# Decoder layer on one core: the first cross tile's output product and first context split moved into the last attention turn

## The chip, the cores and the metric

The program runs on one core of a Trainium2 chip, as one launch. The metric is the device time of an execution in microseconds (us); shorter is better. A core has five engines with a queue each: TensorE (PE; its weight loads are shown as PEld), VectorE (DVE), ScalarE (ACT), GpSimd (POOL) and SyncE (SP), which here only issues DMAs. Each queue runs in the order written. Engines wait for one another through semaphores (wait_ge and then_inc).

## The reference

Everything is float32. x has 2 batches of 1024 tokens of 256 numbers. The layer is

```python
x = x + self_attention(layernorm(x))            # 16 heads of 64, causal, scores / 8, times Wo, plus bo
x = x + cross_attention(ctx, layernorm(x))      # 16 heads of 16, 154 context rows, mask, times W_out, plus b_out
x = x + ffn(layernorm(x))                       # shared FFN 256-1024-256, plus the 2 best of 8 experts, weighted
```

Cross attention uses the context itself, cut in heads, as keys and values; there is no projection of it. A masked key gets -1e20 before the softmax.

## The kernel before

**Numbers.** Most operands of the matrix products are split in a high part (a rounded copy, mostly made by ACT) and a low part (the number minus its high part, mostly made by DVE or POOL).

**Stages.** Self attention goes in 16 turns (TURNS), one for each pair of heads and batch; it ends at about 684 us of the span. The cross stage goes over 16 tiles of 128 tokens and ends near 973 us. Routing and the FFN blocks follow.

**A turn** has 16 steps (STEPS), two heads times 8 tiles of 128 query rows, written in `turn` once for each engine. In step s PE computes the scores of step s+2 (L1447) and transposes the probabilities of step s (L1495). DVE takes the row maxima of step s+2 (L811), ACT exponentiates those scores (L1176). ACT copies the transposed probabilities as high part (L1184) and DVE subtracts for the low part (L820). Eight output units (`weigh_values` L1466, `lower_output` L1191, `take_output` L829) are spread over the steps; units 6 and 7 of a turn (UNIT_BEHIND) run in steps 0 and 1 of the next turn. Behind the last turn they run by themselves. The sums of a turn are inverted, turned by PE (L1474), copied (L1210), written to memory, read back spread over the rows (`spread_inverses`, L464 and L468), and POOL scales the turn's output with them (`scale_turn`, L665). SP then stores the output (L475).

**The last turn** computes no projections for a next one. It carries four preparations instead (`prepare` L1363 to L1372 on PE, `take_prepared` L1200 to L1204 on ACT; steps in PREP_AT): pieces 0 and 1 transpose the two batches' context into ctxT, piece 2 transposes W_out, piece 3 a bias.

**Between turns and tiles.** SP loads Wo (L497), then the first half of x again (L499; its buffer had served the turns), then the attention outputs and mask of tiles 0 and 1 (L490, L494), and, once the last turn is scaled and stored, the second half of x (L509) and the outputs of the tiles from 2 on, each after the product of the tile two before it.

**A cross tile** is one call of `cycle`, with four quarters q of four heads each; the calls are pipelined over tiles. In `cycle(tile)`, quarter 3 holds the output product of the tile two ahead on PE (L1588, 8 row blocks with Wo), its residual and layernorm sums on DVE (`residual`, L891 to L899) and POOL's power of -1/2 (L704). Quarter 0 holds the mask (L932) and normalising (L935) of the next tile on DVE, quarter 1 the transposes of its rows (L1545), their high part (L1278, ACT) and low part (L943, DVE). In quarters 2 and 3 PE computes the next tile's first energies (L1535, L1538) against ctx_hi and ctx_lo. Then come DVE's maxima and shift (L907, L909), ACT's exponentials (L1253, L1254), PE's transposes of them (L1597) and the weighting of values (L1613, L1617). The cycles start at tile -2, where only the product of tile 0 and what follows from it is real, and tile -1. The context is split in ctx_hi (`context_high`, L1258, ACT) and ctx_lo (`context_low`, L917, DVE), four head groups for each batch, in quarter 3 of cycle -2 for batch 0 and of cycle 0 for batch 1.

Of the kernel before, what the change touches and what calls it, by code (L numbers as in the profile page):

```python
# [63 lines left out]
def decoder_layer(nc, x, ctx, mask, wq, wk, wv, bq, bk, bv, wo, bo, w_out, b_out,  # L64
# [30 lines left out]
    with ExitStack() as stack:  # L95
# [92 lines left out]
        q_parts = [[region_r(S) for _ in range(2)] for _ in range(2)]  # L188
        k_hi = [[region_r(S) for _ in range(2)] for _ in range(2)]
        k_lo = [[region_r(S) for _ in range(2)] for _ in range(2)]  # L190
# [28 lines left out]
        ctx_hi, ctx_lo = region_r(NB, NQ, UH, K2), region_r(NB, NQ, UH, K2)  # L219
# [122 lines left out]
        PREP_AT = {2: 0, 6: 1, 10: 2, 14: 3}  # L342
        UNIT_OF = {s: i for i, s in enumerate((4, 5, 8, 9, 12, 13))}
        UNIT_BEHIND = {0: PV_UNITS - 2, 1: PV_UNITS - 1}
        INVERT_AT = 2

# [51 lines left out]
        def tiles(cycle, loop):  # L398
# [10 lines left out]
            peeled(-2, 2)  # L409
# [164 lines left out]
        def _(pool):  # L574
# [110 lines left out]
            pool.wait_ge(v_main_ready, 1)  # L685
            attention(turn, pool.Fori)
            scale_turn(TURNS - 1, 1)

            pool.wait_ge(lo_ready, TURNS * QK)
            pool.wait_ge(o_taken, TURNS * PV_UNITS + FREE)  # L690
            for u in range(2):
                step(pool.memset(pr[u], 0.0))
            pool.sem_inc(zeros_ready, 1)

            def cycle(tile, b, b_next):
# [6 lines left out]
                if ahead.real:  # L702
                    pool.wait_ge(var2_done, ahead.t + 1)
                    pool.tensor_tensor(ln2_r, ln2_var, power[:, 0:1], ALU.pow).then_inc(rstd2_done, 1)  # L704
# [22 lines left out]
        def _(v):  # L727
# [109 lines left out]
            def turn(p, b, next_turn, next_pair, behind):  # L837
# [5 lines left out]
                for s in range(STEPS):  # L843
# [9 lines left out]
                    if next_turn and s in SLOT_OF:  # L853
                        value_parts(it + 1, 1 - b, (SLOTS if behind else FIRST_SLOTS)[SLOT_OF[s]])
                    if not behind and s in TILE_OF:
                        stage1_tile(TILE_OF[s])
# [8 lines left out]

            @contextmanager
# [5 lines left out]
            attention(turn, counted_loop)  # L872
            invert_sums(TURNS - 1, 1)
            for n in UNIT_BEHIND.values():
                take_output(TURNS - 1, 1, n)


# [22 lines left out]

            def shift(tile, q):
# [12 lines left out]
            def context_low(b):  # L914
                for h in range(UH):
                    v.wait_ge(ctx_hi_ready, b * UH + h + 1)
                    v.scalar_tensor_tensor(ctx_lo[:, b, :, h, :], ctxT[:, b, :, :], in_head[:, h:h + 1],  # L917
                                           ctx_hi[:, b, :, h, :].bitcast(F32), ALU.mult, ALU.subtract).then_inc(ctx_ready, 1)

            def cycle(tile, b, b_next):  # L920
                before, last, near, ahead = tile + -2, tile + -1, tile + 1, tile + 2
                for q in range(NQ):
                    if q == 3 and tile.j is None and tile.n in (-2, 0):
                        context_low((tile.n + 2) // 2)
# [31 lines left out]
                    elif q == 3:  # L956
# [3 lines left out]
                        if ahead.real:  # L960
                            v.wait_ge(y_done, ahead.t + 1)
                            after(v, xn2_turned, ahead.t)
                            if ahead.j is None and ahead.n % TB == 0:
                                v.wait_ge(x_again[ahead.n // TB], 16)
                            residual(ahead.t, acc[1][:, 0:D], bo_b[:], y_taken, xn2, ln2_sum, ln_sq, ln2_var,
                                     between=(lambda: cross_output(tile)) if tile.real else None).then_inc(var2_done, 1)
                        elif tile.real:
                            cross_output(tile)

            @contextmanager  # L970
            def counted_tiles(first, end):
# [3 lines left out]
                step.end(end - first)  # L975
            v.wait_ge(rows_in, 64)
            v.wait_ge(ctxT_copied, PREP)
            tiles(cycle, counted_tiles)


# [145 lines left out]
        def _(act):  # L1126
# [79 lines left out]

            def inverse_rows(it, b):
# [4 lines left out]
            def turn(p, b, next_turn, next_pair, behind):  # L1212
                it = p * NB + b
                for s in range(STEPS):
# [13 lines left out]
                    if not behind and s in TILE_OF:  # L1228
                        stage1_tile(TILE_OF[s])
                    if not next_turn and s in PREP_AT:  # L1230
# [25 lines left out]
            def context_high(b):  # L1256
# [455 lines left out]
```

## Time and profile before

| | us |
|---|---|
| Median of 3 runs | 1374.37 (1374.12 to 1375.56) |
| Profiled execution, its own time | 1377.55 |
| Its span | 1375.9 |
| PE busy | 1270.4 (92%) |
| DVE busy | 1035.9 (75%) |
| ACT busy | 853.5 (62%) |
| POOL busy | 501.8 (36%) |

The span runs from the first to the last instruction of the profiled execution, and all times of rows count from its start. Busy times are sums over the engine's instructions; the rest of the span the engine waited. The profile also tells the clock that PE was granted, as a share of 2.4 GHz, and for a wait which engine ended it.

### The profile page before, as it was taken

What the parts mean: (1) busy time and instruction counts of PE and PEld (TensorE: products, weight loads), DVE (VectorE), ACT (ScalarE), POOL (GpSimd) and SP (SyncE); (2) the same over time, 40 slices, a digit from 0 to 9 for tenths busy, and PEclk for the clock granted to TensorE, in tenths of its full rate; (3) what the DMA queues carried; (4) which work ended last, traced back from release to release, by engine and by line L of the source; (5) the groups of instructions that cost most, each with busy time, mean ns of one, the idle gap of its engine ahead of it and who ended that gap; (6) DMA issues with size and microseconds to landing.
All of it is one profiled execution on the core that took longest, in us unless ns stands there. A gap on an engine that the chain in (4) does not pass through costs nothing.

```text
span 1375.9 us, 28623 instructions
## 1 busy us (share of the span) xinstructions
PE 1270.4 (92%) x9118; PEld 1142.5 (83%) x9118; DVE 1035.9 (75%) x2124; ACT 853.5 (62%) x1950; POOL 501.8 (36%) x537
## 2 busy tenths in 40 slices
PE   4799999999999999999879999999497999999997
PEld 3688888888888888888758888888497999999997
DVE  6677777677778777777757777777655888888878
ACT  3577777777778777777734445444334666666651
POOL 4446776666667766665011100001170000000035
PEclk9799999999999999999989999999598999999999
DMA  6301111011101001110431111100525776767745
GB/s 188 104 16 28 32 33 25 31 42 31 37 20 42 17 29 42 31 32 17 131 96 46 54 44 46 43 25 12 168 100 196 220 214 217 219 217 226 221 139 146
DMA packets 120267, 122.99 MB, mean 89 GB/s; under 512 B 20482, under 2 KB 109078, under 8 KB 120086
## 3 DMA queue, kind: packets, MB, share of 16 engines
q1 hardware_dynamic: 116374, 111.81, 26.6%
q0 software_dynamic: 3840, 10.49, 2.4%
q8 instruction: 30, 0.49, 0.2%
q14 instruction: 23, 0.19, 0.0%
HBM read 93.31 MB, written 28.97 MB: 89 GB/s over the span
## 4 chain that ended last, share of the span: by engine, by line
PE 76%; DVE 9%; ACT 7%; issue 3%; POOL 3%; DMA 1%; DVEq 0%; ACTq 0%; SPq 0%; POOLq 0%
PE acc L1650 11%; PE sc L1636 11%; PE acc L1466 11%; PE acc L1394 8%; PE sc L1447 8%; PE tp L1495 8%; PE acc L1588 4%; PE acc L1617 3%; POOL x_sorted L715 2%; PE sc L1535 2%; ACT arena L1176 2%; PE tp L1597 2%; ACT arena_r L1184 1%; DVE arena_r L820 1%; PE sc L1538 1%
## 5 line engine op out<-in xcount | busy, mean ns | idle before, releaser
L811 DVE TENSOR_REDUCE arena<-sc 128x1 f32<-128x128 f32 (+7 forms) x256 | 192.0, 750 | 74.3 <-PE sc L1450 74.3
L820 DVE TENSOR_TENSOR arena_r<-tp,arena_r 128x512 fp32r<-128x512 f32 (+3 forms) x384 | 201.4, 552 | 44.3 <-ACT arena_r L1184 39.0
L1176 ACT ACTIVATE arena<-sc,arena 128x128 f32<-128x128 f32 (+7 forms) x256 | 190.4, 744 | 24.2 <-DVE arena L811 24.2
L1314 ACT ACTIVATE arena<-sc,b1T 128x256 f32<-128x256 f32 x248 | 104.3, 472 | 156.2 <-PE sc L1636 143.2
L1184 ACT ACTIVATE arena_r<-tp 128x512 fp32r<-128x512 f32 (+3 forms) x384 | 176.6, 492 | 37.9 <-PE tp L1495 31.4
L1447 PE MATMUL sc<-arena_r 128*128 128x512 f32 (+3 forms) x768 | 194.7, 362 | 2.1 <-ACT arena L1176 2.1
L1650 PE MATMUL acc<-arena_r 128*128 128x256 f32 x1488 | 189.5, 288 | 5.6 <-DVE arena_r L1051 5.6
L1650 PEld LDWEIGHTS acc<-arena_r 128*128 128x128 f32 x1488 | 184.6, 196 | 5.8 <-issue 5.8
L1495 PE MATMUL tp<-ident,arena 128*128 128x128 f32 x1152 | 177.4, 280 | 12.9 <-DVE arena_r L820 12.9
L1466 PE MATMUL acc<-arena_r 128*128 128x256 f32 (+1 forms) x1280 | 176.8, 285 | 13.2 <-DVE arena_r L820 8.0
L1466 PEld LDWEIGHTS acc<-arena_r 128*128 128x128 f32 x1280 | 161.7, 191 | 17.4 <-DVE arena_r L820 9.3
L656 POOL TENSOR_TENSOR arena_r<-wo_sb,arena_r 64x512 fp32r<-64x512 f32 x120 | 154.4, 1286 | 8.3
L1447 PEld LDWEIGHTS sc<-arena_r 128*128 128x128 f32 x768 | 133.6, 192 | 21.8 <-ACT arena L1176 2.5
L641 POOL CAST arena_r<-wo_sb 64x512 fp32r<-64x512 f32 x120 | 73.3, 611 | 186.1 <-ACT wo_sb L1148 169.4
L1495 PEld LDWEIGHTS tp<-ident,arena 128*128 128x128 f32 x1152 | 123.6, 141 | 20.1 <-DVE arena_r L820 15.8
L1636 PE MATMUL sc<-arena_r 128*128 128x256 f32 x1104 | 136.2, 283 | 0.0
L1636 PEld LDWEIGHTS sc<-arena_r 128*128 128x128 f32 x1104 | 134.1, 192 | 0.0
L1394 PE MATMUL acc<-xT_hi,arena_r 128*128 128x512 f32 x384 | 117.6, 429 | 7.2 <-DVE xT_lo L754 4.6
L722 POOL DMA_INDIRECT context<-y_sorted,dest x16 | 16.1, 1008 | 296.0 <-DMA y_sorted<-arena 291.4
L1191 ACT ACTIVATE arena<-acc 64x256 f32<-64x256 f32 x128 | 48.5, 379 | 69.5 <-PE acc L1466 67.2
L1051 DVE TENSOR_TENSOR arena_r<-arena,arena_r 128x512 fp32r<-128x512 f32 x124 | 86.3, 696 | 4.3
L829 DVE TENSOR_TENSOR x_sb<-acc,arena 64x256 f32<-64x256 f32 x128 | 53.9, 421 | 44.1 <-ACT arena L1191 40.9
(200 smaller groups left out, 2332.4 us busy)
## 6 DMA issues: line engine op xcount, KB each, us to landing
arena<-in_L_ffn_exp_w_dram SPq DMA_DIRECT2D x23, 1024.0 KB, 5.5
arena<-in_L_ffn_exp_w_dram SPq DMA_DIRECT2D x46, 512.0 KB, 3.8
x_sb<-row_inverses SPq DMA_DIRECT2D x32, 256.0 KB, 3.9
attention_out<-x_sb SPq DMA_DIRECT2D x16, 512.0 KB, 2.7
arena<-attention_out SPq DMA_DIRECT2D x16, 512.0 KB, 4.0
x_sorted<-zero_rows SPq DMA_DIRECT2D x46, 128.0 KB, 2.0
arena<-x_sorted SPq DMA_DIRECT2D x23, 256.0 KB, 3.6
y_sorted<-arena SPq DMA_DIRECT2D x23, 256.0 KB, 5.3
```

The source lines that it names most:

```text
L656: i = pool.tensor_tensor(lo[h][other[h], at], new[own[h], :], hi[h][own[h], at].bitcast(F32), ALU.subtract)
L811: v.tensor_reduce(neg_max[:, s % 2:s % 2 + 1], sc[:, (s % 2) * 1024:(s % 2) * 1024 + n], AX.X, ALU.max, negate=True).then_inc(max_done, 1)
L820: v.tensor_tensor(probT_lo[h][:, t0:t0 + m, at], tp[k][:, 0:m * P].rearrange("p (a b) -> p a b", b=P), probT_hi[h][:, t0:t0 + m, at].bitca ...
L1176: act.activation(prob[s % 2][:, 0:n], sc[:, (s % 2) * 1024:(s % 2) * 1024 + n], ACT.Exp, bias=neg_max[:, s % 2:s % 2 + 1], accum_out=row_s ...
L1184: act.activation(probT_hi[h][:, t0:t0 + m, i % 2 * P:(i % 2 + 1) * P], tp[k][:, 0:m * P].rearrange("p (a b) -> p a b", b=P), ACT.Copy).the ...
L1314: y = act.activation(h_raw[k % 2][:, i, :], sc[:, k * 512 + i * BLK:k * 512 + (i + 1) * BLK], ACT.Gelu, bias=b1T[:, ds(first_bias + 2 * k ...
L1394: mm = pe.matmul(bank[:], w[:, kind, c, :], x[:, c, tokens], start=(i == 0), stop=(i == len(terms) - 1))
L1447: pe.matmul(sc[:, at + n0:at + n0 + w], q_parts[b][h][:, i * P:(i + 1) * P], k[b][h][:, n0:n0 + w], start=(r == 0), stop=(r == 1 and not l ...
L1466: mm = pe.matmul(acc[0][:, cols], v_parts[b][:, r, h * P:(h + 1) * P], part[h][:, r, cols], start=(r == 0 and part is probT_hi), stop=(r = ...
L1495: tr = pe.transpose(tp[k][:, r * P:(r + 1) * P], prob[h][:, (t0 + r) * P:(t0 + r + 1) * P], ident[:])
L1636: mm = pe.matmul(sc[:, k * BLK:(k + 1) * BLK], w[:, c, at], x(c), start=(i == 0), stop=(i == len(terms) - 1))
L1650: mm = pe.matmul(acc[tt][:, 0:D], h[:, k, rows], w[:, k, :], start=(k == 0 and i == 0), stop=(k == FJ - 1 and i == 2))
```

## The change

- The output product of tile 0 (16 matrix instructions, L1588) leaves cycle -2. It is now the function `outputs_product`, called with a quarter of its row blocks in each of the steps 12 to 15 of the last turn. Before the first part PE waits for the four preparations and for Wo.
- The preparations move from steps 2, 6, 10, 14 to steps 0, 3, 6, 9.
- The split of batch 0's context leaves cycle -2: a head group each in steps 1, 4, 7, 10 of the last turn, on ACT behind the step's exponential and on DVE behind the step's low part. To have free memory for it, the score parts of a batch now lie together, and so do a batch's ctx_hi and ctx_lo.
- DVE does tile 0's residual (`first_residual`) between the take_output of units 6 and 7 behind the last turn. POOL does the power for it ahead of the last turn's scaling, and clears the buffers pr between the two.
- Cycle -2 is gone; the cycles start at tile -1.

```diff
-        q_parts = [[region_r(S) for _ in range(2)] for _ in range(2)]
-        k_hi = [[region_r(S) for _ in range(2)] for _ in range(2)]
-        k_lo = [[region_r(S) for _ in range(2)] for _ in range(2)]
+        score_parts = [[[region_r(S) for _ in range(2)] for _ in range(3)] for _ in range(NB)]
+        q_parts, k_hi, k_lo = [[of_batch[i] for of_batch in score_parts] for i in range(3)]
...
-        ctx_hi, ctx_lo = region_r(NB, NQ, UH, K2), region_r(NB, NQ, UH, K2)
+        ctx_hi, ctx_lo = [None] * NB, [None] * NB
+        for b in range(NB):
+            ctx_hi[b], ctx_lo[b] = region_r(NQ, UH, K2), region_r(NQ, UH, K2)
+            assert b > 0 or place_r[0] <= scores_at + 6 * S
...
-        PREP_AT = {2: 0, 6: 1, 10: 2, 14: 3}
+        PREP_AT = {0: 0, 3: 1, 6: 2, 9: 3}
...
+        CONTEXT_AT = {1 + 3 * h: h for h in range(UH)}
+        Y_FROM = STEPS - 4
...
-            peeled(-2, 2)
+            peeled(-1, 2)
...
+            def inverse_deviation_2(tile):
+
+                pool.wait_ge(var2_done, tile.t + 1)
+                pool.tensor_tensor(ln2_r, ln2_var, power[:, 0:1], ALU.pow).then_inc(rstd2_done, 1)
             attention(turn, pool.Fori)
-            scale_turn(TURNS - 1, 1)
-
-            pool.wait_ge(lo_ready, TURNS * QK)
-            pool.wait_ge(o_taken, TURNS * PV_UNITS + FREE)
+            inverse_deviation_2(Tile(None, 0))
             for u in range(2):
                 step(pool.memset(pr[u], 0.0))
             pool.sem_inc(zeros_ready, 1)
+            scale_turn(TURNS - 1, 1)
...
+                    if not next_turn and s in CONTEXT_AT:
+                        context_low(0, CONTEXT_AT[s])
...
+            def context_low(b, h):
+                v.wait_ge(ctxT_copied, b + 1)
+                v.wait_ge(ctx_hi_ready, b * UH + h + 1)
+                v.scalar_tensor_tensor(ctx_lo[b][:, :, h, :], ctxT[:, b, :, :], in_head[:, h:h + 1],
+                                       ctx_hi[b][:, :, h, :].bitcast(F32), ALU.mult, ALU.subtract).then_inc(ctx_ready, 1)
...
+            def first_residual(tile, between):
+
+                v.wait_ge(y_done, tile.t + 1)
+                after(v, xn2_turned, tile.t)
+                if tile.j is None and tile.n % TB == 0:
+                    v.wait_ge(x_again[tile.n // TB], 16)
+                residual(tile.t, acc[1][:, 0:D], bo_b[:], y_taken, xn2, ln2_sum, ln_sq, ln2_var, between=between
+                         ).then_inc(var2_done, 1)
...
+            attention(turn, counted_loop)
+            invert_sums(TURNS - 1, 1)
+            take_output(TURNS - 1, 1, UNIT_BEHIND[0])
             v.wait_ge(rows_in, 64)
             v.wait_ge(ctxT_copied, PREP)
+            first_residual(Tile(None, 0), None)
+            take_output(TURNS - 1, 1, UNIT_BEHIND[1])
             tiles(cycle, counted_tiles)
...
+            def context_high(b, h):
+                act.activation(ctx_hi[b][:, :, h, :], ctxT[:, b, :, :], ACT.Copy, scale=in_head[:, h:h + 1]
+                               ).then_inc(ctx_hi_ready, 1)
...
+                    if not next_turn and s in CONTEXT_AT:
+                        if s == min(CONTEXT_AT):
+                            act.wait_ge(lo_ready, TURNS * QK)
+                            act.wait_ge(ctxT_copied, 1)
+                        context_high(0, CONTEXT_AT[s])
...
+                    if not next_turn and s >= Y_FROM:
+                        if s == Y_FROM:
+                            pe.wait_ge(ctxT_copied, PREP)
+                            pe.wait_ge(w_in, 32)
+                        outputs_product(Tile(None, 0), range((s - Y_FROM) * J // 4, (s - Y_FROM + 1) * J // 4))
+
+            def outputs_product(tile, rows=range(J)):
+
+                if rows[0] == 0:
+                    pe.wait_ge(o_staged[tile.odd], tile.half * 16 + 16)
+                for r in rows:
+                    mm = pe.matmul(acc[1][:, 0:D], oT[tile.odd][:, r, :], wo_sb[:, r, :], start=(r == 0), stop=(r == J - 1))
+                if rows[-1] == J - 1:
+                    mm.then_inc(y_done, 1)
```

## Rows read from the trace of the kernel before

**Rows 1.** Page, part 1: each engine's busy time, share of the span, instructions.

```profile
PE 1270.4 (92%) x9118; PEld 1142.5 (83%) x9118; DVE 1035.9 (75%) x2124; ACT 853.5 (62%) x1950; POOL 501.8 (36%) x537
```

**Rows 2.** Windows of 1 us: length, engines' busy time (x), PEclk, DMA share, GB/s.

```profile
674.00:675.00 1.00, 0.16 (x2) 0.19 (x3) 1.00 (x2) 1.00 (x2) 0.00 (x0) 1.00 0.06 15
...
692.00:693.00 1.00, 0.00 (x0) 0.00 (x0) 0.00 (x0) 0.00 (x0) 1.00 (x1) 0.88 0.00 0
...
703.00:704.00 1.00, 1.00 (x6) 0.90 (x5) 0.00 (x0) 0.66 (x2) 0.00 (x0) 1.00 0.00 0
...
962.00:963.00 1.00, 1.00 (x9) 1.00 (x8) 0.42 (x1) 0.13 (x1) 0.00 (x0) 0.71 0.27 94
```

**Rows 3.** Timeline, last turn to tile 0: start, us, engine, line, operation [idle before <-releaser].

```profile
680.90 2.11 PE L1466 MATMUL acc<-arena_r 128*128 128x256 f32 x16 [0.92 <-DVE x_sb L829]
...
683.46 0.43 DVE L829 TENSOR_TENSOR x_sb<-acc,arena 64x256 f32<-64x256 f32 x1 [2.61 <-ACT arena L1191]
...
684.38 3.69 PE L1588 MATMUL acc<-wo_sb,arena 128*128 128x256 f32 x16
684.52 2.89 ACT L1258 ACTIVATE arena_r<-context,in_head 128x616 fp32r<-128x616 f32 x4
...
685.46 3.17 DVE L917 SCALAR_TENSOR_TENSOR arena_r<-context,in_head,arena_r 128x616 fp32r<-128x616 f32 x4 [1.56 <-ACT arena_r L1258]
...
688.66 0.42 DVE L891 TENSOR_TENSOR x_sb<-acc,x_sb 128x256 f32<-128x256 f32 x1
...
690.71 0.23 DVE L932 TENSOR_SCALAR arena<-arena 128x154 bf16<-128x154 int32 x1
690.87 2.34 POOL L665 TENSOR_TENSOR x_sb<-x_sb 128x1024 f32<-128x1024 f32 x1 [30.43 <-DMA x_sb<-row_inverses]
...
694.08 0.55 POOL L704 TENSOR_TENSOR arena<-arena,power 128x1 f32<-128x1 f32 x1 [0.18 <-POOL arena L692]
...
695.08 0.69 PE L1545 MATMUL tp<-ident,arena 128*128 128x128 f32 x2 [7.01 <-DVE arena L935]
...
696.65 0.40 SPq L490 DMA_DIRECT2D arena<-attention_out  x1
...
697.51 0.88 PE L1535 MATMUL sc<-arena_r 128*128 128x308 f32 x2 [1.75 <-DVE arena_r L943]
...
705.38 0.60 PE L1597 MATMUL tp<-ident,arena 128*128 128x128 f32 x4
...
716.80 3.62 PE L1588 MATMUL acc<-wo_sb,arena 128*128 128x256 f32 x16
```

**Rows 4.** Timeline inside the last turn: steps 1 and 2, 10 and 11, and 15.

```profile
647.20 0.38 ACT L1191 ACTIVATE arena<-acc 64x256 f32<-64x256 f32 x1 [1.90 <-PE acc L1466]
...
648.31 0.30 PE L1363 MATMUL acc<-ident,arena 128*128 128x128 f32 x1
...
649.14 0.62 PE L1447 MATMUL sc<-arena_r 128*128 128x384 f32 x2
...
649.59 1.71 ACT L1200 ACTIVATE context<-acc 64x308 f32<-64x308 f32 x4
...
665.74 1.01 ACT L1176 ACTIVATE arena<-sc,arena 128x896 f32<-128x896 f32 x1
...
666.55 1.08 DVE L811 TENSOR_REDUCE arena<-sc 128x1 f32<-128x896 f32 x1
...
667.95 1.05 ACT L1176 ACTIVATE arena<-sc,arena 128x896 f32<-128x896 f32 x1
...
676.97 1.17 PE L1495 MATMUL tp<-ident,arena 128*128 128x128 f32 x8 [1.00 <-DVE arena_r L820]
```

**Rows 5.** Timeline of a cross tile in full flow, at the full clock.

```profile
925.35 0.38 PE L1545 MATMUL tp<-ident,arena 128*128 128x128 f32 x2
...
928.16 0.55 PE L1535 MATMUL sc<-arena_r 128*128 128x308 f32 x2
...
928.59 0.55 PE L1535 MATMUL sc<-arena_r 128*128 128x308 f32 x2
```

More of the change, by code:

```diff
@@ L702, in cycle @@
                 if ahead.real:
-                    pool.wait_ge(var2_done, ahead.t + 1)
-                    pool.tensor_tensor(ln2_r, ln2_var, power[:, 0:1], ALU.pow).then_inc(rstd2_done, 1)
+                    inverse_deviation_2(ahead)
                 if last.real:
@@ L871, in counted_loop @@
                 step.end(end - first)
[L872 to L875, printed above, removed]
             def x_tile(t):
@@ L912, in shift @@
                 i.then_inc(shifted_done, 1)
[L914 to L918, printed above, removed]
             def cycle(tile, b, b_next):
@@ L922, in cycle @@
                 for q in range(NQ):
-                    if q == 3 and tile.j is None and tile.n in (-2, 0):
-                        context_low((tile.n + 2) // 2)
+                    if q == 3 and tile.j is None and tile.n == 0:
+                        for h in range(UH):
+                            context_low(1, h)
                     of_unit = tile if q < 2 else near
@@ L960, in cycle @@
                         if ahead.real:
[L961 to L966, printed above, removed]
+                            first_residual(ahead, (lambda: cross_output(tile)) if tile.real else None)
                         elif tile.real:
@@ L1254, in cross_exp @@
                 act.activation(pr[u][:, :, 0:KR], energy[u][:, :, P:K2], ACT.Exp, scale=CD ** -0.5).then_inc(cexp_done, 1)
-            def context_high(b):
-                for h in range(UH):
-                    act.activation(ctx_hi[:, b, :, h, :], ctxT[:, b, :, :], ACT.Copy, scale=in_head[:, h:h + 1]
-                                   ).then_inc(ctx_hi_ready, 1)
             def cycle(tile, b, b_next):
@@ L1264, in cycle @@
                 for q in range(NQ):
-                    if q == 3 and tile.j is None and tile.n in (-2, 0):
-                        context_high((tile.n + 2) // 2)
+                    if q == 3 and tile.j is None and tile.n == 0:
+                        for h in range(UH):
+                            context_high(1, h)
                     if tile.real:
@@ L1522, in _ @@
             pe.wait_ge(v_main_ready, 1)
-            pe.wait_ge(w_in, 32)
             pe.wait_ge(rest_in, 16 * UH * NB)
@@ L1535, in energies @@
                         pe.matmul(bank, xn2_parts[tile.odd][:, q // 2, q % 2, :],
-                                  keys[:, b, q, 2 * a:2 * a + 2, :].rearrange("p h k -> p (h k)"),
+                                  keys[b][:, q, 2 * a:2 * a + 2, :].rearrange("p h k -> p (h k)"),
                                   start=(part == 0), stop=False)
@@ L1581, in besides @@
                     if ahead.real:
-                        pe.wait_ge(o_staged[ahead.odd], ahead.half * 16 + 16)
                         if last.real:
@@ L1586, in besides @@
                             pe.wait_ge(y_taken, near.t + 1)
-                        for r in range(J):
-                            mm = pe.matmul(acc[1][:, 0:D], oT[ahead.odd][:, r, :], wo_sb[:, r, :], start=(r == 0), stop=(r == J - 1))
-                        mm.then_inc(y_done, 1)
+                        outputs_product(ahead)
             def cycle(tile, b, b_next):
```

## The prediction

> **What bounds the kernel now.** I read the page first: TensorE (PE) is busy 92% of the span [rows 1], so time can be had only where PE stands still or runs at its lower clock. The busy shares by slice have a hole between the last attention turn and the first cross tile, so I next took that stretch in steps of 1 us and then the timeline. There PE's clock is at half level (1.2 GHz) from 692.8 us to 703 us, with nothing running for microseconds before [rows 2].
>
> The timeline says why [rows 3]. After the last output unit (L1466 at 680.90, taken by VectorE's L829 at 683.46) PE multiplies the first tile's output product (L1588, 3.69 us from 684.38), then stands still for 7.01 us until it may turn the normalised rows (L1545 at 695.08). It waits for VectorE, VectorE for GpSimd's L704 at 694.08, and L704 needs the residual of tile 0 (L891 at 688.66 to L932 at 690.71). But the residual is done at 690.7; L704 runs 3.4 us later, because in GpSimd's queue the last turn's scaling L665 stands ahead of it, which idled 30.43 us for its DMA and ends at 693.2. So two things are in series that need not be: product plus residual behind the last output unit, and the power behind the scaling. My end point is the first transpose of cross tile 0 (L1597 at 705.38) [rows 3]; behind it the code is the same.
>
> **What it removes.** In the new order the product is done in the last turn's steps 12 to 15, the context split of batch 0 in steps 1, 4, 7, 10. The residual stands between the two last L829: VectorE idles 2.61 us there, and the residual lasts 690.71 - 688.66 = 2.05 us plus handoff [rows 3], so that wait hides it. The power (0.55 us) is ahead of the scaling and runs beside the last L829 (0.43 us). Counted without any change of the turn itself: L829 ends at 683.89; mask product 0.23; normalising with handoffs, from L704's end 694.63 to L1545 at 695.08, 0.45; L1545 starts at 684.6. From there to the first energies (L1535 at 697.51) took 2.43 us, less 0.31 because the two transposes take 0.38 at the full clock against 0.69 [rows 3, 5]: 686.7. Two quarters of energies, 4 x 0.43 = 1.72 us, by the spacing 928.16 to 928.59 [rows 5], and tile 1's product 3.69: L1597 at 692.1. Against 705.38 that is 13.25 us earlier.
>
> **What it adds: the turn gets longer.** The last turn has no projections, and its engines work in a ring: ScalarE's exponential (L1176) of step s+2 waits for VectorE's maximum (L811), that for PE's scores. The added instructions sit in the queues of that ring.
>
> Context split, four times: 0.72 us of ScalarE (2.89/4) and 0.79 us of VectorE (3.17/4) [rows 3]. VectorE's half waits for ScalarE's half, which stands behind the exponential; the next row maximum is queued behind VectorE's half, and the next exponential waits for it. Around step 10: exponential 0.99 + 0.72 + 0.79 + maximum 1.08 + 0.14 for handoffs = 3.7 us from one exponential to the next, against 667.95 - 665.74 = 2.2 now [rows 4]: +1.5. By their own widths the other three come to +1.5, +1.5 and +1.4. Together 5.9.
>
> Preparations, moved from steps 2, 6, 10, 14 to 0, 3, 6, 9: PE's transposes of a context piece take 649.14 - 648.31 = 0.83, ScalarE's four copies 1.71 us [rows 4]. Piece 0 now falls in the 1.90 us that ScalarE idles ahead of L1191 at 647.20 [rows 4]; I charge 0.55 of PE's part and take back 1.7 at step 2. Piece 1 costs 1.6 at step 3 and gives back 1.2 at step 6, where the small piece 2 comes. Together -0.8.
>
> Product, in four parts of 3.69/4 = 0.92 us. Parts 2 and 3 lie in waits of PE for the probability split (1.00 us idle ahead of L1495 at 676.97) [rows 4]: nothing, but 0.9 each without that cover. Part 1 stands ahead of the last scores, part 4 ahead of output unit 6, both on the path: +1.8.
>
> Knock-on, where output unit and row maximum meet out of step: +0.9, an estimate from following the three queues step by step with these durations. The turn is longer by 5.9 - 0.8 + 1.8 + 0.9 = 7.8 us. Both ends: if the ring hides all of the split but ScalarE's own 4 x 0.72 and half of the product, 2.9 - 0.8 + 0.9 = 3.0. It can't be less, as these instructions can't overlap in one queue. If each split costs the whole 3.6 us of its period, 14.4 - 0.8 + 1.8 = 15.4. I stay at 7.8, since each term follows from queue order.
>
> Waits added: at step 12 PE waits for the staged outputs of tile 0. The inverses that start their DMA chain leave ScalarE some 2.1 us later than now (the first split is ahead of them). All of those loads were in at 674.x, where the DMA share is 0.06 [rows 2], so this load is in by 676 at the latest, and step 12's product comes at 675.9: no wait. Edits with no price: the memory split of context and score parts, and the memset of the remainder buffers, ahead of a scaling that waits for its DMA anyway.
>
> **Sum.** 13.25 - 7.8 = 5.4 us. The profiled execution has a span of 1375.9 us and took 1377.55, 3.2 above the median of 1374.37; the change comes out at 1372.1 for that execution and 1369.0 for the median.
>
> **Rivals.**
> Clock falls all the same (1371.4). From the last unit to the energies PE has some 3.7 us with only three transposes in it. For a fall: the clock also fell at 962.x while PE's row is busy, in cross work of transposes and narrow products [rows 2]. Against: it held for some 4.7 us of full idleness from 688.1 to 692.8 [rows 2, 3]. From energies to L1597 takes 705.38 - 697.51 = 7.87 us at the low clock, 5.41 at full: up to 2.5 us of the gain goes.
> The Trainium skill (TensorE: Matmul & The Clock Gate, Part 4: PE-mode transpose) says that transposes don't count as busy for the clock as other matmuls do. By that rule the three transposes don't guard the gap, the clock falls, and 1371.4 is the result; the fall at 962.x agrees.
>
> The ring hides the split (1364 to 1366.5). For it: ScalarE idles before L1191. Against: the rows at step 10 show the exponential following its maximum and the copies with hardly a gap. At a turn 3.0 longer the gain is 10.2: 1364.1.
>
> The load of tile 2's outputs is late (1370 to 1373). Its issue (696.65) follows the last scaling's store, which shifts with the turn; it is in by 703 [rows 2, 3], so by 710.8 with 7.8 added. Tile 2's product, at 716.80 now, comes at 711.4: 0.6 us to spare, and each us beyond is lost in full, since the rest of tile 0 is queued behind it on PE.
>
> The turn eats it (slower, 1376.5). In the four split steps VectorE waits inside its queue for ScalarE, so no maximum, output unit or probability split moves meanwhile, and PE stops two steps on. If each costs its whole 3.6 us period, the turn is 15.4 longer, 2.1 slower in all. It decides above a lengthening of 13.25 us. Against: the same rows give 1.5 per split.
>
> **Numbers.** A change within 0.2% (2.7 us) can't be told from none here. Forecast 0.42; clock falls 0.27; ring hides 0.13; late load 0.08; turn eats it 0.10. Faster by over 0.2% (under 1371.6): 0.42 + 0.13 + half of the clock case (0.14) + a third of the late load (0.03) = 0.72. Within: the rest of those two, 0.18, and half of the last, 0.05. Slower, under a heavier ring than the one priced: 0.05. Range 1365.5 to 1373.8: it leaves out the turn case and the far end of the hidden one, some 0.16.
>
> **What would show it.** L1588's first instances inside the turn, four groups of 0.92 us; L1258 and the context half of VectorE four times between exponentials, the gap of the pair around step 10 at about 3.7 us; unit 6 some 7.8 us after its place now (677.9); L891 for tile 0 between the two last L829; the power before the last L665; the wait ahead of L1545 under 1 us; first energies at 694.5, L1597 at 700; PE's clock row full through 690 to 705 (half: the clock rival); no wait at tile 2's product. I am wrong in the main term if the turn grows by under 4 or over 12 us, and wrong throughout if L1597 is not earlier.

## The result, and the profile after

The changed kernel takes 1371.01 us (median of 8 runs), the kernel before 1374.88 in the runs beside it: a ratio of 0.9972, 95% interval 0.9961 to 0.9983. That is 3.9 us or 0.28% less; forecast were 5.4. The profiled execution took 1371.41 us with a span of 1369.8.

The page, part 1 (busy us, share, instructions) and the row of PE's clock in tenths of full speed over 40 slices:

```profile
PE 1270.5 (93%) x9118; PEld 1142.8 (83%) x9118; DVE 1036.5 (76%) x2124; ACT 853.8 (62%) x1950; POOL 499.7 (36%) x537
...
PEclk9899999999999999999999999999699999999999
```

The work is nearly the same: the busy times differ by 0.1% or less, GpSimd's by 0.4% [rows 1]. What changed is waiting.

Timeline from the last output units to tile 0 (start, us, engine, line), the lines that answer to [rows 3]. L1482 is the output unit, L834 its taking, L1535 the product, L898 the residual, L669 the scaling, L693 the power, L1574 the row transposes, L1564 the energies, L1623 the transposes of tile 0:

```profile
681.99 1.03 PE L1535 MATMUL acc<-wo_sb,arena 128*128 128x256 f32 x4
...
682.67 2.20 PE L1482 MATMUL acc<-arena_r 128*128 128x256 f32 x16
...
685.66 0.41 DVE L898 TENSOR_TENSOR x_sb<-acc,x_sb 128x256 f32<-128x256 f32 x1
...
687.85 0.55 POOL L693 TENSOR_TENSOR arena<-arena,power 128x1 f32<-128x1 f32 x1 [28.68 <-DVE arena L906]
...
688.34 0.43 DVE L834 TENSOR_TENSOR x_sb<-acc,arena 64x256 f32<-64x256 f32 x1 [0.58 <-ACT arena L1202]
...
689.45 0.41 PE L1574 MATMUL tp<-ident,arena 128*128 128x128 f32 x2 [0.27 <-DVE arena L946]
...
691.67 0.88 PE L1564 MATMUL sc<-arena_r 128*128 128x308 f32 x2 [1.81 <-DVE arena_r L954]
...
695.75 2.36 POOL L669 TENSOR_TENSOR x_sb<-x_sb 128x1024 f32<-128x1024 f32 x1 [6.94 <-DMA x_sb<-row_inverses]
...
699.41 0.60 PE L1623 MATMUL tp<-ident,arena 128*128 128x128 f32 x4
```

The wait of 7.01 us ahead of the row transposes [rows 3] is 0.27 us now; residual and power stand where they were to stand, and tile 0's transposes come at 699.41 instead of 705.38. But the first energies take 0.88 us a pair, which is the low clock. Windows of 1 us of the same run (length, busy PE, PEld, DVE, ACT, POOL, granted clock, DMA share, GB/s):

```profile
659.00:660.00 1.00, 0.91 (x3) 0.74 (x4) 0.45 (x1) 1.00 (x4) 0.17 (x1) 0.68 0.00 0
...
690.00:691.00 1.00, 0.00 (x0) 0.00 (x0) 0.24 (x1) 0.71 (x2) 0.00 (x0) 0.54 0.03 8
...
697.00:698.00 1.00, 1.00 (x6) 0.87 (x6) 0.00 (x0) 0.81 (x2) 1.00 (x1) 1.00 0.00 0
...
720.00:721.00 1.00, 1.00 (x10) 0.91 (x10) 0.63 (x3) 0.75 (x3) 0.00 (x0) 0.90 0.00 0
```

The clock falls to 1.2 GHz three times: inside the last turn at 659.4 (for 3.4 us), in the gap at 690.1 (until 697), and in tile 1 at 720.8 (3.4 us). Before there was one fall here, 692.8 to 703 [rows 2].

Where the clock falls differs even between executions with the same code. Kernel e5 below is the changed kernel up to the last output unit, and in its profiled execution the clock stays full through the whole turn (window, busy times, granted clock):

```profile
640.00:690.00 50.00, 41.48 (x289) 34.72 (x288) 35.88 (x69) 34.49 (x84) 3.15 (x4) 1.00 0.31 90
```

Its turn is as long as the changed kernel's, 50.0 us, so the fall inside the turn cost nothing that can be seen.

For all kernels of this study, one profiled execution each, the same stretches in us. "Turn" is from the last projection transposes of the turn before to the start of the last output's taking on VectorE; then on to the row transposes, to the first energies, to tile 0's first probability transposes, and from these to the last logits of the cross stage.

| kernel | turn | to rows | to energies | to tile 0 | to last logits | ratio to before, 95% interval |
|---|---|---|---|---|---|---|
| before | 43.7 | 11.6 | 2.4 | 7.9 | 268.1 | |
| changed | 50.0 | 1.2 | 2.2 | 7.7 | 269.0 | 0.9972 (0.9961, 0.9983) |
| e1 preparations alone | 42.6 | 11.8 | 2.4 | 8.0 | 268.2 | 0.9993 (0.9984, 1.0002) |
| e2 split behind the turn | 48.0 | 5.7 | 2.5 | 7.0 | 270.9 | 0.9980 (0.9971, 0.9989) |
| e3 product behind the turn | 48.4 | 7.7 | 2.4 | 7.4 | 270.6 | 1.0007 (0.9998, 1.0016) |
| e4 power behind the scaling | 49.9 | 11.2 | 2.5 | 6.8 | 271.0 | 1.0047 (1.0033, 1.0061) |
| e5 gap of PE filled | 50.0 | 1.1 | 2.2 | 5.3 | 273.0 | 0.9962 (0.9948, 0.9975) |
| e6 VectorE's split a step later | 51.5 | 1.1 | 2.2 | 6.9 | 270.8 | 0.9971 (0.9960, 0.9982) |
| e7 product in one piece | 51.7 | 1.1 | 2.2 | 8.1 | 268.2 | 0.9980 (0.9970, 0.9989) |
| e8 split on GpSimd | 48.4 | 1.1 | 2.2 | 6.9 | 268.1 | 0.9964 (0.9949, 0.9980) |
| e9 e8, product later | 42.6 | 1.1 | 2.3 | 6.9 | 267.9 | 0.9915 (0.9902, 0.9929) |
| e10 e9, batch 1's split on GpSimd too | 43.9 | 1.1 | 2.2 | 8.1 | 267.5 | 0.9896 (0.9879, 0.9914) |
| e11 e10, gap filled | 43.9 | 1.2 | 2.2 | 5.2 | 273.4 | 0.9913 (0.9899, 0.9926) |
| e12 e2, product later | 42.6 | 5.7 | 2.5 | 8.1 | 268.2 | 0.9953 (0.9939, 0.9966) |

The profiled executions are not all typical of their kernels: those of e2, e5, e10 and e11 were the slowest of theirs (1375.65, 1374.40, 1364.43 and 1366.89 us), that of e9 the fastest (1359.32). The turn hardly feels this (changed, e4 and e5 have the same code in it and 49.9 to 50.0 us), the last stretch can.

The changed kernel by this table: the turn +6.3, the three stretches to tile 0 together -10.8, the rest of the cross stage +0.9: -3.6, against 3.9 for the medians (2.3 to 5.4 by the interval). Of the 5.97 us at tile 0's transposes, 1.5 had been won ahead of the last turn in this one pair of executions (a clock fall less near the start) and are not the change's.

### The profile page after: what moved, and what is told of

It is laid out like the page before. It is cut to its first block, busy times and chain, and to the rows that moved or that the text cites. A ratio compares the mean times of both kernels' runs of the same rounds, so it can differ in the third digit from the quotient of the medians.

```text
span 1369.8 us, 28627 instructions
## 1 busy us (share of the span) xinstructions
PE 1270.5 (93%) x9118; PEld 1142.8 (83%) x9118; DVE 1036.5 (76%) x2124; ACT 853.8 (62%) x1950; POOL 499.7 (36%) x537
## 4 chain that ended last, share of the span: by engine, by line
PE 76%; DVE 9%; ACT 7%; issue 3%; POOL 3%; DMA 1%; DVEq 0%; ACTq 0%; SPq 0%; POOLq 0%
PE acc L1676 11%; PE sc L1662 11%; PE acc L1482 11%; PE acc L1410 8%; PE sc L1463 8%; PE tp L1511 8%; PE acc L1535 4%; PE acc L1643 3%; PE sc L1564 2%; POOL x_sorted L720 2%; ACT arena L1187 2%; PE tp L1623 2%; ACT arena_r L1195 2%; DVE arena_r L825 1%; PE sc L1567 1%
## 5 line engine op out<-in xcount | busy, mean ns | idle before, releaser
L1195 ACT ACTIVATE arena_r<-tp 128x512 fp32r<-128x512 f32 (+3 forms) x384 | 176.6, 492 | 37.8 <-PE tp L1511 31.8
L1482 PE MATMUL acc<-arena_r 128*128 128x256 f32 (+1 forms) x1280 | 177.2, 285 | 13.9 <-DVE arena_r L825 8.0
L1482 PEld LDWEIGHTS acc<-arena_r 128*128 128x128 f32 x1280 | 162.1, 191 | 18.0 <-DVE arena_r L825 9.3
L834 DVE TENSOR_TENSOR x_sb<-acc,arena 64x256 f32<-64x256 f32 x128 | 53.9, 421 | 43.7 <-ACT arena L1202 40.6
```

The source lines that it names most:

```text
L1195: act.activation(probT_hi[h][:, t0:t0 + m, i % 2 * P:(i % 2 + 1) * P], tp[k][:, 0:m * P].rearrange("p (a b) -> p a b", b=P), ACT.Copy).the ...
L1482: mm = pe.matmul(acc[0][:, cols], v_parts[b][:, r, h * P:(h + 1) * P], part[h][:, r, cols], start=(r == 0 and part is probT_hi), stop=(r = ...
```

## The experiments

**The four edits, one at a time.**

e1, the kernel before with

```diff
-        PREP_AT = {2: 0, 6: 1, 10: 2, 14: 3}
+        PREP_AT = {0: 0, 3: 1, 6: 2, 9: 3}
```

> The kernel before with one edit: the preparations in steps 0, 3, 6, 9 instead of 2, 6, 10, 14. My reading of the two traces: between the exponentials of the last turn this move gives +0.2, -1.75, +1.6, -1.3 us, so the turn gets about 1.2 us shorter and the time with it: 1373.7. Rival: the move is worth nothing by itself, the copies of ScalarE only change places, and the 1.2 us belong to the other edits: 1374.9.

Measured 1374.15 us against 1375.36, a ratio whose interval includes 1; the turn is 1.1 us shorter. The size is the theory's, but the time alone couldn't have told it. The exponentials of the last turn follow each other after 3.25, 1.08, 0.99, 3.08, 1.59, 1.51, 1.74, 2.31, 2.29, 2.18, 2.07, 3.21, 3.21 us here (steps 2 to 15, from their starts in the timeline). This row is the measure for what follows.

e2, the changed kernel with the split out of the turn:

```diff
-                    if not next_turn and s in CONTEXT_AT:
-                        context_low(0, CONTEXT_AT[s])
...
             first_residual(Tile(None, 0), None)
             take_output(TURNS - 1, 1, UNIT_BEHIND[1])
+            for h in range(UH):
+                context_low(0, h)
```

and the same for ScalarE's part, behind `inverse_rows`.

> The changed kernel with batch 0's context split taken out of the turn and put behind it (ScalarE's four pieces behind the inverse rows, VectorE's four behind its last output unit). Theory: the four pieces cost the ring 6.6 us, so the turn from its first output unit to unit 6 shrinks from 42.1 to 35.5 us; behind it, 0.7 + 3.2 us more before the rows are normalised. Net -2.7: 1368.3. Rival: the turn is long because of product and preparations, the split is nearly hidden in it: turn 41, net +3: 1374.

Measured 1372.53 us. The turn, by the table, lost only 2.0 us instead of the 6.6 of the theory. But the rival isn't true either: the exponentials follow each other as in e1 to 0.02 us, down to the last pair, where it takes 7.74 us instead of 3.21. The timeline of e2 at step 12 (L1532 is the product, L1460 the scores):

```profile
671.21 1.10 PE L1532 MATMUL acc<-wo_sb,arena 128*128 128x256 f32 x4 [1.89 <-DMA arena<-attention_out]
671.96 1.86 PE L1460 MATMUL sc<-arena_r 128*128 128x512 f32 x4
...
674.00 1.23 DVE L816 TENSOR_REDUCE arena<-sc 128x1 f32<-128x1024 f32 x1 [3.18 <-PE sc L1463]
```

PE stands 1.89 us for the DMA of tile 0's attention outputs, with the last scores queued behind the wait; then its clock has fallen, and those scores take 1.86 us for 1.2. In the changed kernel the splits delay PE so much that the load is there first. So the cost of one edit hid the wait of another. Of the 4.5 us that the last pair is longer, 0.6 are part 1's own (the changed kernel has 3.84 there without a wait); the other 3.9 are the wait and the low clock behind it.

e3, product and residual behind the turn:

```diff
             turn_inverses(TURNS - 1, 1)
+            pe.wait_ge(ctxT_copied, PREP)
+            pe.wait_ge(w_in, 32)
+            outputs_product(Tile(None, 0))
...
-            first_residual(Tile(None, 0), None)
             take_output(TURNS - 1, 1, UNIT_BEHIND[1])
+            first_residual(Tile(None, 0), None)
```

> The changed kernel with tile 0's product behind the turn's inverses, as before, and its residual behind the last output unit; the power stays ahead of the last scaling. Theory: the turn shrinks by 0.8 to 1.4 us (parts 1 and 4), product and residual come back in series for about 7.1 us, and PE's clock stays full, which gives back 2.4: 1374.5. Rival: the product's place alone carries the gain and the turn does not shrink: 1378.

Measured 1375.95 us, no gain over the kernel before. The turn is 1.6 us shorter than the changed one's, slightly over the theory. The stretch to the rows grows by 6.5. Its timeline shows product and residual in series (L1530, L898, then the rows L1572):

```profile
687.60 3.69 PE L1530 MATMUL acc<-wo_sb,arena 128*128 128x256 f32 x16
...
691.33 0.42 DVE L898 TENSOR_TENSOR x_sb<-acc,x_sb 128x256 f32<-128x256 f32 x1 [4.00 <-PE acc L1530]
...
694.61 0.62 PE L1572 MATMUL tp<-ident,arena 128*128 128x128 f32 x2 [3.32 <-DVE arena L946]
```

The clock fell all the same, at 694.7, right behind the 3.32 us of idleness ahead of the rows, so the 2.4 us that the theory gave back for it did not come. Against e1, e3 has the split in the turn and no product: 48.4 - 42.6 = 5.8 us for the four splits. The product and the residual cost 1.6 us in the turn and save 6.5 behind it.

e4, the power behind the scaling:

```diff
+            scale_turn(TURNS - 1, 1)
             inverse_deviation_2(Tile(None, 0))
             for u in range(2):
                 step(pool.memset(pr[u], 0.0))
             pool.sem_inc(zeros_ready, 1)
-            scale_turn(TURNS - 1, 1)
```

> The changed kernel with GpSimd's power and the clearing of the remainder buffers behind the last turn's scaling, as before. Theory: this order is binding: the scaling ends at 698.1 us, the rows of tile 0 are normalised at about 698.9 instead of 689.0, and the time rises by about 9.5 to 1380.5, above the kernel before. Rival: the residual was what held the rows, the order at GpSimd costs under 1 us: 1371.

Measured 1382.25 us, slower than the kernel before, with an interval wholly above 1. The clearing of the buffers moved too, but it stands behind the power, and it is the power that the rows wait for: one instruction of 0.55 us at the wrong place of GpSimd's queue costs more than the whole change brings. Timeline of e4:

```profile
697.01 2.34 POOL L669 TENSOR_TENSOR x_sb<-x_sb 128x1024 f32<-128x1024 f32 x1 [36.53 <-DMA x_sb<-row_inverses]
699.53 0.55 POOL L693 TENSOR_TENSOR arena<-arena,power 128x1 f32<-128x1 f32 x1 [0.18 <-POOL x_sb L669]
...
700.61 0.66 PE L1574 MATMUL tp<-ident,arena 128*128 128x128 f32 x2 [10.35 <-DVE arena L946]
```

**The clock in the gap.** e5, the changed kernel with products that nobody reads:

```diff
+            def idle_products(n):
+                for _ in range(n):
+                    pe.matmul(sc[:, 1536:1792], xT_hi[:, 0, 0:P], xT_hi[:, 0, 0:2 * P], start=True, stop=True)
...
+            idle_products(6)
             turn_inverses(TURNS - 1, 1)
...
                         turn_rows(xn2).then_inc(xn2_turned, 1)
+                        if tile.j is None and tile.n == -1:
+                            idle_products(12)
```

> The changed kernel with products that nobody reads in the gap of PE: 6 of 256 columns behind output unit 7 and 12 behind the turned rows of tile 0, into score banks that are free then. Theory: the lower clock from 690.4 to 697 us costs 2.4 us of the gain; with the gap filled the clock holds, from the first energies to tile 0's first transposes takes 5.4 instead of 7.7 us, and the time is 1368.6 less or more 0.3 for what the extra products themselves delay. Rival: the clock falls for all that, or the extra products cost as much as they give: 1371 to 1372.

Measured 1369.30 us, ratio 0.9962, whose interval overlaps the changed kernel's. The local part came as computed: from energies to tile 0 takes 5.3 us, with the clock full. Then it fell in tile 0 instead, for 10.2 us. Windows of 2 us of e5:

```profile
696.00:698.00 2.00, 2.00 (x11) 1.77 (x10) 1.43 (x3) 1.26 (x3) 0.04 (x1) 1.00 0.05 9
...
706.00:708.00 2.00, 2.00 (x13) 1.65 (x13) 0.48 (x2) 1.03 (x3) 0.00 (x0) 0.66 1.05 357
708.00:710.00 2.00, 1.63 (x8) 1.19 (x7) 1.48 (x3) 0.28 (x1) 0.00 (x0) 0.50 1.17 303
```

The stretch to the last logits is 273.0 us instead of 269.0. But this execution took 1374.40 us; the other four took 1369.01 to 1369.73, with mean granted clocks of 0.973 to 0.976 against its 0.972, close to the theory's 1368.6. So in the one execution that can be looked into, the fall was moved on into cross work and took the gain back. That it does so as a rule is not shown, and neither is a gain in the time.

**What the split costs in the ring.** e6, VectorE's part one step later:

```diff
-                    if not next_turn and s in CONTEXT_AT:
-                        context_low(0, CONTEXT_AT[s])
+                    if not next_turn and s - 1 in CONTEXT_AT:
+                        context_low(0, CONTEXT_AT[s - 1])
```

> The changed kernel with VectorE's part of the context split one step later (steps 2, 5, 8, 11), so that it never waits in VectorE's queue for ScalarE's part of the same step. Theory: what costs is the order ScalarE's part, VectorE's part, row maximum, exponential in series; now one of the two parts lies beside the other chain, and each split costs about 0.8 instead of 1.6 us: turn 39 instead of 42.1, time 1367.8. Rival: the 0.79 us of VectorE and 0.72 us of ScalarE are paid wherever they stand: turn 42, time 1371.

Measured 1371.79 us; the turn became 1.5 us longer, not 3 shorter. By the starts of the exponentials the first piece does get cheaper: over the two gaps that it touches it adds 1.19 us to e1 (1.66 in the changed kernel). The second begins so too, with 0.69 in the gap with ScalarE's half (the changed kernel has 1.48 there). But VectorE's half of it now meets the scaling of GpSimd, and the gap with that half is 3.97 us, 1.51 in e1. Timeline of e6:

```profile
655.52 2.37 POOL L669 TENSOR_TENSOR x_sb<-x_sb 128x1024 f32<-128x1024 f32 x1 [18.60 <-DMA x_sb<-row_inverses]
...
655.95 2.59 DVE L876 SCALAR_TENSOR_TENSOR arena_r<-context,in_head,arena_r 128x616 fp32r<-128x616 f32 x1
...
658.47 0.81 DVE L816 TENSOR_REDUCE arena<-sc 128x1 f32<-128x640 f32 x1
```

Elsewhere this operation takes 0.86 us; here 2.59, ending 0.65 us after the scaling does. PE then waits 2.7 us, and in this wait, at 659.6, its clock falls for 6.8 us. The Trainium skill (SBUF — State Buffer, Who interferes with whom) says that a VectorE operation with two inputs from SBUF contends with a GpSimd operation that reads SBUF, and that the later of the two is fully blocked. The rows agree: 0.65 of its 0.86 us lie behind the end of the scaling. So this run doesn't settle what the order alone is worth; it shows what an edit's new neighbours can cost.

e7, the product in one piece:

```diff
-                    if not next_turn and s >= Y_FROM:
-                        if s == Y_FROM:
-                            pe.wait_ge(ctxT_copied, PREP)
-                            pe.wait_ge(w_in, 32)
-                        outputs_product(Tile(None, 0), range((s - Y_FROM) * J // 4, (s - Y_FROM + 1) * J // 4))
+                    if not next_turn and s == STEPS - 1:
+                        pe.wait_ge(ctxT_copied, PREP)
+                        pe.wait_ge(w_in, 32)
+                        outputs_product(Tile(None, 0))
```

> The changed kernel with the product of tile 0 in one piece behind step 15's transposes, not in four parts. Theory: parts 2 and 3 lose the waits that hide them (+1.8), part 1's delay of some 0.6 before the last scores is gone: turn and time 1.2 to 1.5 longer, 1372.4. Rival: the parts cost on PE wherever they stand, so one piece costs the same: 1371.

The turn is 1.7 us longer than the changed one's, a little over the theory's 1.2 to 1.5, so cutting the product in parts is worth that much. Measured 1371.57 us, ratio 0.9980; against the changed kernel's 0.9972 the intervals overlap, so the time neither confirms nor denies it.

e8, the split on GpSimd:

```diff
+            def context_parts(h):
...
+                hi, lo = ctx_hi[0][:, :, h, :], ctx_lo[0][:, :, h, :]
+                pool.tensor_scalar(hi, ctxT[:, 0, :, :], in_head[:, h:h + 1], None, ALU.mult).then_inc(ctx_hi_ready, 1)
+                pool.wait_ge(ctx_hi_ready, h + 1)
+                step(pool.tensor_tensor(lo, ctxT[:, 0, :, :], hi.bitcast(F32), ALU.subtract))
+                pool.tensor_scalar(lo, lo.bitcast(F32), in_head[:, h:h + 1], None, ALU.mult).then_inc(ctx_ready, 1)
```

> The changed kernel with the context split of batch 0 wholly on GpSimd, in steps 1, 4, 10 and 12 of the last turn, three operations a piece (multiply by the head's mask, subtract, multiply), where GpSimd idled for 20 and 28 us. Theory: GpSimd is no part of the ring, so the 6.6 us of the split go: turn 35.5, time 1364.5. Rival: GpSimd's operations slow VectorE's or come too late (the pieces take over 3 us each and the scaling behind them starts late): turn 40 and more, 1369 and more.

Measured 1370.66 us. The exponentials are back at e1's pace to 0.02 us each, so the split is out of the ring. A piece takes 5.2 us of GpSimd. But the turn stops at 48.4, as in e2, and for the same reason: the last gap is 8.09 us, and PE waits for the load. Timeline of e8 (L692 to L695 are a piece, L1542 the product):

```profile
645.75 1.84 POOL L692 TENSOR_SCALAR arena_r<-context,in_head 128x616 fp32r<-128x616 f32 x1 [8.93 <-ACT context L1223]
647.67 1.39 POOL L694 TENSOR_TENSOR arena_r<-context,arena_r 128x616 fp32r<-128x616 f32 x1
649.16 1.82 POOL L695 TENSOR_SCALAR arena_r<-arena_r,in_head 128x616 fp32r<-128x616 f32 x1
...
670.31 1.43 PE L1542 MATMUL acc<-wo_sb,arena 128*128 128x256 f32 x4 [2.20 <-DMA arena<-attention_out]
```

**The late load.** e12 is e2, and e9 is e8, both with the product later:

```diff
-                    if not next_turn and s >= Y_FROM:
-                        if s == Y_FROM:
+                    if not next_turn and s in (STEPS - 3, STEPS - 2):
+                        if s == STEPS - 3:
                             pe.wait_ge(ctxT_copied, PREP)
                             pe.wait_ge(w_in, 32)
-                        outputs_product(Tile(None, 0), range((s - Y_FROM) * J // 4, (s - Y_FROM + 1) * J // 4))
+                        outputs_product(Tile(None, 0), range(0, 3) if s == STEPS - 3 else range(3, 6))
...
-            for n in UNIT_BEHIND.values():
-                weigh_values(TURNS - 1, 1, n)
+            weigh_values(TURNS - 1, 1, UNIT_BEHIND[0])
+            outputs_product(Tile(None, 0), range(6, J))
+            weigh_values(TURNS - 1, 1, UNIT_BEHIND[1])
```

> The kernel with batch 0's split behind the turn on ScalarE and VectorE, and the product later as above; nothing on GpSimd. One edit against the run with the split behind. Theory of the late load: the turn falls from 48.0 to 43.6 us, and the time by 4.4, to 1368. Rival, the product's own cost on PE: turn 47 and more, 1372.

> The kernel with batch 0's split on GpSimd, and the product later: three row blocks in step 13, three in step 14, two between output units 6 and 7. Theory: in that kernel, and in the one with the split behind the turn, PE stood 1.9 to 2.2 us at step 12 for the DMA of tile 0's attention outputs, its clock fell, and the next scores came late: the turn stopped at 48 us though the split was out of it. With the product behind the load's arrival (670.3 us) the turn is that of the moved preparations, 42.6, plus about 1 for the parts: 43.6, and the time 1365.5. Rival: the product's own 3.7 us on PE, not the load, make the turn 48: then it stays over 47 and the time at 1370.

e12: 1368.36 us. e9: 1363.38 us. In both the turn is 42.6 us, that of e1, which has no product in it at all, so the parts cost nothing at these places. e12 differs from e2 by this edit alone, and its turn is 5.4 us shorter. 4.5 of them are in the last gap between exponentials, which held the wait (3.9) and part 1 (0.6); the other 0.9 are behind it, where part 4 had stood ahead of output unit 6. So theory and rival each have a share, and the load has the larger one. Timeline of e9 (L1542 the product, L1489 the output units):

```profile
669.73 1.46 PE L1542 MATMUL acc<-wo_sb,arena 128*128 128x256 f32 x6
...
671.97 1.46 PE L1542 MATMUL acc<-wo_sb,arena 128*128 128x256 f32 x6
...
674.12 2.10 PE L1489 MATMUL acc<-arena_r 128*128 128x256 f32 x16
...
676.05 1.08 PE L1542 MATMUL acc<-wo_sb,arena 128*128 128x256 f32 x4
```

None of the three waits for the load. The last stands where PE idles anyway for the taking of unit 6. e9 is faster than both kernels beyond any interval here: 11.8 us below the 1375.22 of the runs beside it.

e12 also prices the split's move. In the turn, on ScalarE and VectorE, the split costs 5.8 us; behind the turn it costs 4.5 (5.7 us to the rows instead of 1.2). So the move of the split into the turn was a loss by itself, and e12, without it and with the product better placed, is faster than the changed kernel: a ratio of 0.9953 (up to 0.9966) against 0.9972 (from 0.9961). As these intervals still touch, the time makes this likely and not certain.

**Two steps further.** e10 gives batch 1's split to GpSimd too, e11 also fills the gap as e5 did:

```diff
-                    if q == 3 and tile.j is None and tile.n == 0:
-                        for h in range(UH):
-                            context_low(1, h)
...
+                if tile.j is None and tile.n in (-1, 0, 1):
+                    for h in {-1: (0, 1), 0: (2,), 1: (3,)}[tile.n]:
+                        context_parts(h, 1)
```

> The same, with batch 1's context split on GpSimd too, four pieces of some 5.2 us behind its work of cycles -1, 0 and 1, instead of on ScalarE and VectorE in tile 0's last quarter. Theory: there VectorE's four pieces (3.2 us) and ScalarE's first (0.7) lie on the chain, so from tile 0's first transposes to the last logits it gets some 3 us shorter: 1362.5. Rival: PE's product of tile 2 (3.6 us) covers them and nothing changes, 1365.5; or a piece holds up GpSimd's power for a later tile and the time rises.

> The same with the 6 and 12 unread products in PE's gap. Theory: the clock holds over the gap, from the first energies to tile 0's first transposes takes 5.3 instead of 7 to 7.7 us: another 2 off, 1360.5. Rival: what is gained there is lost later to a fall of the clock inside tiles 0 to 2, as the run with the filled gap and nothing else had it (273.0 instead of 269.0 us from the transposes to the last logits): 1362.5.

e10: 1363.17 us, e9's median to 0.2 us, and the stretch to the last logits is 267.5 against 267.9. The rival holds by the profile: the 3.9 us on the chain there bring nearly nothing when they go. The ratio (0.9896) is lower than e9's, but the intervals overlap.

The turn of e10 is 43.9 us, 1.3 more than e9's, with the same work in it. The exponentials keep e1's pace to the last; it is the late load again. Here its issue on SP takes 2.27 us instead of 0.58, and PE waits for it at step 13:

```profile
673.29 1.53 PE L1542 MATMUL acc<-wo_sb,arena 128*128 128x256 f32 x6 [1.02 <-DMA arena<-attention_out]
```

e11 has the same wait (1.16 us) and the same turn. So e9's place for the product is only just behind the load, and the load doesn't always come at the same time.

e11: 1364.24 us, no better than e10. It repeats e5: 5.2 us to tile 0, then 273.4 to the last logits. Neither the theory's 1360.5 nor the rival's 1362.5 came; the profile is as the rival had it. In both kernels with a filled gap the fall came later instead, and in none of the other profiles is there one at that place. e9 or e10 is the version to keep; which of them is not told by these runs.

## Why the prediction was right, and where not

**Sign and mechanism.** Sign right, and the mechanism right in the main. Product, residual and power did leave the series behind the turn; e4 and e3 show that power and product were each needed. The time, 1371.01, lies in the range, 2.0 us above the forecast and within 0.4 of the 1371.4 of the clock rival. That the sum came so near is in part luck: what the change removes was put 2.4 us too high and what it adds 1.5 too high, and the two errors partly cancel. Luck too is that tile 0's transposes came at 699.4, as forecast (700): the clock cost 2.3 us there, the shorter turn and the stretch ahead of it gave 1.5 each.

**What it removes (13.25 us).** 10.8 measured. Nearly all of the miss is the clock: it had been put at full for the energies and the product, and it fell at 690.1. From energies to tile 0 took 7.7 us, not 5.4. The clock rival had priced this at 2.5 us, and 13.25 - 2.5 is the 10.8 measured. The step that failed is the choice between the two cases. I had weighed the 4.7 us for which the clock held in full idleness [rows 2, 3] above its fall at 962 in cross work. The 0.41 us of transposes at 689.45 did not keep the clock; no run here tells them from plain idleness. e5 supports that it is the gap that brings this fall on, as with products in it the clock holds over it.

**What it adds (7.8 us).** 6.3 measured. By term, from the starts of the exponentials: the splits 5.9 forecast, 5.8 by e3 against e1. (The gaps that the four pieces touch grow by 1.66, 1.75, 1.54 and 1.73 us in the changed kernel, 6.7 in all and a little more each than the forecast's 1.4 to 1.5, and 0.8 come back behind the last.) The gap around step 10 was to be 3.7 and is 3.8:

```profile
668.21 1.01 ACT L1187 ACTIVATE arena<-sc,arena 128x896 f32<-128x896 f32 x1
...
669.20 0.82 ACT L1219 ACTIVATE arena_r<-context,in_head 128x616 fp32r<-128x616 f32 x1
...
670.12 0.86 DVE L876 SCALAR_TENSOR_TENSOR arena_r<-context,in_head,arena_r 128x616 fp32r<-128x616 f32 x1 [1.01 <-ACT arena_r L1219]
670.90 1.08 DVE L816 TENSOR_REDUCE arena<-sc 128x1 f32<-128x896 f32 x1
...
672.01 1.01 ACT L1187 ACTIVATE arena<-sc,arena 128x896 f32<-128x896 f32 x1 [1.24 <-DVE arena L816]
```

These are the five links in the order in which they were added up (timeline of the changed kernel). The preparations: -0.8 forecast, -1.1 measured (e1). The product: 1.8 forecast, 1.6 by the changed kernel against e3. The knock-on of 0.9 was the mis-sized term: nothing of it is left, as the other three terms make up the 6.3. The gap behind step 13's exponential is 2.40 us, 3.08 before and 3.21 in e1: there the turn gets back what the late row maxima had cost in the step before.

**The wait at step 12.** "No wait" is right for the changed kernel (the first part runs at 673.45 with no idleness ahead of it), but I hadn't seen what it hangs on. Counted from the last projection transposes, the first part runs at 35.2 us there. In e2 and e8 PE was ready for it at 29.6 and the load came at 31.5 and 31.8; in e10 and e11 it came at 33.9. With the 2.9 us of ScalarE that the rival "the ring hides the split" had left in the turn, PE would have been ready at some 32.5 (an estimate from these numbers), so up to 1.4 us of wait could have come on top of that rival's 1364.1. Its price lacked this term; a ring that hides the whole split runs into all of it, as e2 did.

**Given back later (0.9 us).** Not in the forecast. The profile has a clock fall in tile 1 for it, of 3.4 us. It is seen in the changed kernel, e2, e3, e4 and e6, and not in e1, e7, e8, e9, e10 and e12, whose stretch to the last logits is 267.5 to 268.2, as the kernel before's. That the fall is what costs the 0.9 us is argued from this alone, and what decides whether it comes stays open.

**The other rivals.** Tile 2's load was not late: its product runs at 710.83 without a wait. The turn did not eat the gain.

## To carry to other kernels

When work is moved ahead into a stretch that is bound by latency, its price is read from the in-order queues: where the added operation waits in its engine's queue for another engine's part, both parts are paid in full in that pass round the ring (1.5 to 1.75 us for 0.72 + 0.79 here). Give such work to an engine outside the ring, even at several times the duration (20.8 us on GpSimd in place of 6 on ScalarE and VectorE). Price the place each piece leaves as well as the one it goes to: the split cost more in the turn than behind it. And look up the arrival of every load that the moved work needs against the shortest turn you hope for, not the present one: the cost of one edit can hide the wait of another.

## What was unexpected about the hardware

A VectorE operation of 0.86 us took 2.59 beside a GpSimd operation that began 0.43 us earlier (e6), while GpSimd's 12 operations of e8 left VectorE's work in the turn as it was (19 low parts with a mean of 524 ns, in e2 20 with 533; these read one input from PSUM, which is a likely reason and was not tested). With products of no use in the gap PE's clock stayed up through it and fell for 10.2 us some 12 to 15 us later in both profiles that had them (e5, e11), in work that ran at full clock in the kernel before. And a fall of 3.4 us inside the last turn, with PE 91% busy in the microsecond in which it came (659.4 us, changed kernel), was absent in another execution of the same code and changed the turn's length by nothing that can be seen.
